# The leftover keys of eight attention heads in one exponential, in a fused decoder layer

**Profile.** The page is one execution under the profiler, slowest core; times in us unless marked ns, Lnnn a source line. Parts: engine busy times, 40 slices in busy tenths (PEclk is TensorE's granted clock), DMA queues, the critical chain, the costliest instruction groups (busy, mean ns, idle before and its releaser), DMA issues.

```text
span 2145.5 us, 43467 instructions
## 1 busy us (share of the span) xinstructions
PE 1971.7 (92%) x11070; PEld 1054.7 (49%) x11070; DVE 1715.4 (80%) x3253; ACT 1509.0 (70%) x4264; POOL 754.0 (35%) x1070
## 2 busy tenths in 40 slices
PE   7989898999999999999999998899739999999994
PEld 3545455322322233222322232333539999999994
DVE  5889976799999999999999999999535555555554
ACT  4655565899999999999999999999403333233333
POOL 0112112244444444444444441142443333333332
PEclk9989989999999999999999999999859999999997
DMA  4111104966768676766768576854632222222225
GB/s 159 45 44 74 59 25 110 218 119 101 130 115 130 133 102 130 124 121 120 112 134 139 107 134 128 150 93 96 181 107 35 37 37 37 36 36 36 37 37 169
DMA packets 135743, 211.13 MB, mean 98 GB/s; under 512 B 41146, under 2 KB 104378, under 8 KB 134474
## 3 DMA queue, kind: packets, MB, share of 16 engines
q1 hardware_dynamic: 107864, 150.18, 38.3%
q0 software_dynamic: 26240, 59.00, 10.4%
q10 hardware_dynamic: 1554, 1.05, 0.2%
HBM read 136.40 MB, written 73.74 MB: 98 GB/s over the span
## 4 chain that ended last, share of the span: by engine, by line
PE 44%; ACT 25%; issue 14%; DVE 11%; DMA 3%; SPq 2%; POOL 1%; ACTq 1%; DVEq 0%; POOLq 0%
ACT w_all L1892 20%; PE psum L2142 12%; PE psum L2152 11%; PE psum L673 7%; DVE neg_max L1731 7%; PE psum L1545 4%; PE psum L1489 3%; POOL list_all L341 1%; PE psum L1511 1%; DMA vst<-v_all 1%; PE psum L2129 1%; ACT w_all L1028 1%; PE psum L700 1%; PE psum L1516 1%; DVE stats L2346 0%
## 5 line engine op out<-in xcount | busy, mean ns | idle before, releaser
L1892 ACT ACTIVATE w_all<-psum,neg_max 128x512 f32<-128x512 f32 x1632 | 1093.3, 789 | 21.6 <-DVE neg_max L1731 18.8
L1731 DVE TENSOR_REDUCE neg_max<-psum 128x1 f32<-128x512 f32 x1600 | 981.2, 678 | 13.2 <-PE psum L1545 9.9
L1545 PE MATMUL psum<-qst,kst 96*128 96x512 bf16 x1536 | 465.0, 384 | 48.3 <-ACT w_all L1892 39.5
L1892 ACT ACTIVATION_READ_ACCUMULATOR w_all<-psum,neg_max 128x1 f32 x1632 | 505.3, 310 | 0.0
L2191 ACT ACTIVATE hid<-psum,b 128x128 f32<-128x128 f32 x568 | 161.9, 368 | 383.0 <-PE psum L2142 352.8
L1489 PE MATMUL psum<-w_all 128*32 128x512 f32 x3072 | 410.2, 607 | 1.6 <-DVE w_all L1749 1.1
L1545 PEld LDWEIGHTS psum<-qst,kst 96*128 96x128 bf16 x1536 | 120.5, 97 | 539.2 <-ACT w_all L1892 487.9
L1799 POOL TENSOR_TENSOR w_all<-vst,inv 128x64 f32<-128x64 f32 x384 | 108.2, 290 | 581.3 <-DVE inv L1646 580.5
L2142 PE MATMUL psum<-xst,w 128*128 128x128 f32 x2272 | 267.3, 276 | 0.0
L2142 PEld LDWEIGHTS psum<-xst,w 128*128 128x128 f32 x2272 | 261.5, 193 | 0.1
L2152 PE MATMUL psum<-area,hid 128*128 128x256 f32 x1136 | 256.9, 379 | 0.0
(11 more groups left out here) (234 smaller groups left out, 2020.9 us busy)
## 6 DMA issues: line engine op xcount, KB each, us to landing
kst<-k_parts SPq DMA_DIRECT2D x384, 112.0 KB
k_parts<-spare POOLq DMA_DIRECT2D x52, 336.0 KB, 4.0
w_all<-in_W SPq DMA_DIRECT2D x16, 1024.0 KB
area<-in_ctxT SPq DMA_DIRECT2D x16, 896.0 KB, 4.8
qst<-q_parts SPq DMA_DIRECT2D x192, 64.0 KB
v_all<-area POOLq DMA_DIRECT2D x13, 896.0 KB, 4.7
vst<-v_all SPq DMA_DIRECT2D x31, 224.0 KB
q_parts<-spare POOLq DMA_DIRECT2D x24, 256.0 KB, 3.0
```

The source lines that it names most:

```text
L1545: pe.matmul(psum[:, 2 * sbuf + i, :], kst[:, h, j, t * P:(t + 1) * P], qst[:, h, j, :], start=True, stop=True).then_inc(scores_ready, 1)
L1731: v.tensor_reduce(neg_max[:, sbuf, i:i + 1], psum[:, 2 * sbuf + i], AX_X, ALU.min) \
L1892: act.activation(probs_at[pb][:, j, :], psum[:, 2 * sbuf + i, :], ACT.Exp, bias=neg_max[:, sbuf, i:i + 1], scale=-1.0, accum_out=sums[:, t ...
```

**Timings so far.**

| | before |
|---|---|
| median of three runs | 2155.55 us |
| the profiled execution's own time | 2147.36 us |
| its span | 2145.5 us |
| TensorE busy | 1971.7 us (92%) |
| VectorE busy | 1715.4 us (80%) |
| ScalarE busy | 1509.0 us (70%) |
| GpSimd busy | 754.0 us (35%) |
| exponentials of the attention (line 1892) | 1632 |
| row maxima of full and 64-key tiles (line 1731) | 1600 |

**Task.**

```python
def _L0_xattn_ref(queries, keys, values, Wq, bq, Wk, bk, Wv, bv, Wo, bo):
    N, L, _ = queries.shape          # 8, 512
    S = keys.shape[1]                # 1601
    H, D = (16, 16)
    q = (queries @ Wq + bq).reshape(N, L, H, D)
    k = (keys @ Wk + bk).reshape(N, S, H, D)
    v = (values @ Wv + bv).reshape(N, S, H, D)
    sm = jnp.einsum('nlhd,nshd->nlhs', q, k) / math.sqrt(D)
    sm = jax.nn.softmax(sm, axis=1)  # over the queries, not the keys
    attn = jnp.einsum('nlhs,nshd->nlhd', sm, v).reshape(N, L, H * D)
    return attn @ Wo + bo
```

**Change tried.** The last keys of both halves of a round (eight heads) are scored together, as a third group behind the two groups of the second half's first tile (tile 13). GpSimd copies them beforehand from the loaded keys into a small zeroed tile, `odd_keys`, one column for each half, after tiles 0 and 9 of its own loop; eight matmuls in four groups of 32 rows write one PSUM bank, accumulating the two halves. One maximum, one exponential (into a buffer of its own, `odd_probs`) and one column of sums follow; the products with the values are as many as before and read `odd_probs`. The last tile of each half (12 and 25) has one group of two exponentials left. Loads of queries and keys signal on a semaphore apart from those of values: TensorE waits for the first alone, GpSimd for the second before it scales the values of a half's first tile. The staging of projected keys moves to another place in SBUF, with waits on GpSimd for it.

```diff
-                sp.dma_start(qst[at, h], qd).then_inc(heads_loaded[h], 16)
+                sp.dma_start(qst[at, h], qd).then_inc(queries_loaded[h], 16)
...
-                at = ODD_AT[j]
+                at = ODD_AT[j] + h
...
-            score_buf = [k % SCORE_BUFS for k in range(N_SUB - 1)] + [1]
+            score_buf = [k % SCORE_BUFS for k in range(N_SUB - 1)] + [None]
+            ODD_TILE, ODD = ST - 1, 2
+            def subs_of(tile):
+                if tile == ODD_TILE:
+                    return [(0, 2 * tile)]
+                if tile == ODD_TILE + 1:
+                    return [(0, 2 * tile - 1), (1, 2 * tile), (ODD, 2 * tile + 1)]
+                if tile == N_TILE - 1:
+                    return [(0, 2 * tile)]
+                return [(0, 2 * tile), (1, 2 * tile + 1)]
...
+                    if sub == ODD:
+                        pe.wait_ge(odd_placed, 2 * (it + rounds_on) + 2 + ODD_BASE)
+                        pe.wait_ge(exp_done, head_free(k, 0, it))
+                        for j in range(GH):
+                            for g in range(2):
+                                last = pe.matmul(psum[ODD_AT[j]:ODD_AT[j] + PAD, 2 * sbuf, :], odd_keys[:, g, j, :],
+                                                 qst[:, g, j, :], start=g == 0, stop=g == 1)
+                        last.then_inc(scores_ready, 2)
+                        return
...
-                            pe.wait_ge(heads_loaded[h], LOADS * (it + rounds_on + 1))
+                            pe.wait_ge(queries_loaded[h], QUERIES_BASE[h] + QUERY_LOADS * (it + rounds_on + 1))
...
                         scores(tile, 1, h, t, it)
+                        scores(tile, ODD, h, t, it)
...
                 def scale_values(tile, it):
                     h, t = divmod(tile, ST)
                     pb = prob_buf[tile]
+                    if t == 0:
+                        wait_alone(pool, (heads_loaded[h], VALUE_LOADS * (it + 1)))
...
+                def place_odd(tile, it):
+                    if tile in PLACE_AT:
+                        g = PLACE_AT.index(tile)
+                        at = (ST - 1) * P + TAIL
+                        wait_alone(pool, (queries_loaded[g], QUERIES_BASE[g] + QUERY_LOADS * (it + 1)))
+                        pool.tensor_copy(odd_keys[:, g, :, g:g + 1], kst[:, g, :, at:at + 1]).then_inc(odd_placed, 1)
+                PLACE_AT = (0, 9)
```

More of the change, by code:

```diff
@@ L386, in load_queries_keys @@
                         .rearrange("(b r) (g j d) s -> r g b d j s", r=2, g=G, j=GH)[r, g, b]
-                    sp.dma_start(kst[at, h, :, r * SU:(r + 1) * SU], kd).then_inc(heads_loaded[h], 16)
+                    sp.dma_start(kst[at, h, :, r * SU:(r + 1) * SU], kd).then_inc(queries_loaded[h], 16)
         def load_values(sp, b, g):
@@ L486, in decoder_layer @@
             weights_loaded, more_loaded, pos_loaded = sem("weights_loaded"), sem("more_loaded"), sem("pos_loaded")
+            queries_loaded = (weights_loaded, more_loaded)
             (kz_ready, gh_ready, bh_ready, gate_z_ready, pv_ready, bw_z_ready, kv_ready, mix_out_ready, mix_stats_ready,
@@ L1159, in unit_v @@
                     if u == 2:
-                        v.wait_ge(heads_loaded[0], LOADS)
+                        v.wait_ge(heads_loaded[0], VALUE_LOADS)
                     for j in js:
@@ L1330, in decoder_layer @@
             inv = sb("inv", [P, N_TILE, GH])
-            k1_out = spare[:, 0:2 * PARTS * KC].rearrange("p (i n s) -> p i n s", i=2, n=PARTS)
+            k1_out = w1_all[:, E - 1].rearrange("p c h -> p (c h)")[:, 0:PARTS * KC].bitcast(BF16) \
+                .rearrange("p (i n s) -> p i n s", i=2, n=PARTS)
+            odd_probs = spare[:, 2 * C * L:].bitcast(F32)
+            odd_keys = sb("odd_keys", [STACK, 2, GH, PAD], BF16)
+            odd_placed, ODD_BASE = wo_scaled, 2
             (pads_zeroed, scores_ready, max_ready, exp_done, inv_ready, v_scaled_ready, pv_done,
@@ L1336, in decoder_layer, with heads_of @@
             attn_stored = (sem("attn_stored0"), sem("attn_stored1"))
-            score_buf = [k % SCORE_BUFS for k in range(N_SUB - 1)] + [1]
+            score_buf = [k % SCORE_BUFS for k in range(N_SUB - 1)] + [None]
[8 more added lines that the diff above has]
+                return [(0, 2 * tile), (1, 2 * tile + 1)]
+            def heads_of(tile, sub, i):
+                if tile == N_TILE - 1:
+                    return 3 if i == 1 else 1
+                return 2 if sub == ODD else 1
+            QUERIES_BASE = (16 * len(weights), 16 * len(more_weights))
+            QUERY_LOADS, VALUE_LOADS = 16 * 3 * len(Q_SLOTS), 16 * (4 + GH)
             full_turns = N_TILE % (P_BUFS - 1)
@@ L1474, in attend_sync @@
                     sp.wait_ge(attn_stored[h], 16 * GH * NG // 2 + OPEN)
-            LOADS = 16 * (3 * len(Q_SLOTS) + 4 + GH)
             def attend_tensor(pe):
@@ L1496, in pv @@
                             last = pe.matmul(psum[j * PAD:(j + 1) * PAD, 6, :], v_scaled[:, V_ODD, j, :],
-                                             probs_at[pb][:, 2, :], start=False, stop=True)
+                                             odd_probs, start=False, stop=True)
                     last.then_inc(pv_done, 1)
@@ L1521, in scores @@
                 def scores(tile, sub, h, t, it):
-                    k = 2 * tile + sub
-                    sbuf = score_buf[k % N_SUB]
-                    if t == ST - 1 and sub == 0:
-                        for i in range(2):
-                            pe.wait_ge(exp_done, head_free(k, i, it))
+                    rounds_on, here = divmod(tile, N_TILE)
+                    for n, k in subs_of(here):
+                        if n == sub:
+                            k += N_SUB * rounds_on
+                            break
+                    else:
+                        return
+                    sbuf = score_buf[k % N_SUB]
+                    if sub == ODD:
[6 more added lines that the diff above has]
+                        last.then_inc(scores_ready, 2)
+                        return
+                    for i in range(2):
+                        pe.wait_ge(exp_done, head_free(k, i, it))
+                        if t == ST - 1:
                             for s in range(2):
@@ L1530, in scores @@
                                                  start=True, stop=True)
[L1531 to L1546, removed]
+                        else:
+                            j = 2 * sub + i
+                            last = pe.matmul(psum[:, 2 * sbuf + i, :], kst[:, h, j, t * P:(t + 1) * P],
+                                             qst[:, h, j, :], start=True, stop=True)
+                        last.then_inc(scores_ready, heads_of(here, sub, i))
                 def sum_rows(b, t):
@@ L1719, in tile_step @@
                     if not is_over(tile, it):
-                        for sub in range(2):
-                            k = 2 * tile + sub
+                        rounds_on, here = divmod(tile, N_TILE)
+                        for sub, k in subs_of(here):
+                            k += N_SUB * rounds_on
                             sbuf = score_buf[k % N_SUB]
-                            if tile % ST == ST - 1 and sub == 1:
+                            if sub == ODD:
                                 v.wait_ge(scores_ready, 2 * (N_SUB * it + k) + 2)
@@ L1731, in tile_step @@
                                 v.tensor_reduce(neg_max[:, sbuf, i:i + 1], psum[:, 2 * sbuf + i], AX_X, ALU.min) \
-                                    .then_inc(max_ready, 1)
+                                    .then_inc(max_ready, heads_of(here, sub, i))
                     if tile < LAG:
@@ L1790, in attend_gpsimd @@
                 pool.wait_ge(q_stored, 16 * PARTS * B)
+                pool.wait_ge(x1_stored, 16 * B)
+                pool.wait_ge(k_lo, KJ * FIRST_UNITS)
+                pool.memset(odd_keys[:], 0.0).then_inc(odd_placed, 1)
+                pool.wait_ge(odd_placed, ODD_BASE)
                 def scale_values(tile, it):
@@ L1811, in scale_values @@
                         v_scaled[:, V_ODD, :, 0:DH], vst[:, h, ST].rearrange("p (j d) -> p j d", j=GH),
-                        inv[:, tile, 2:3].rearrange("p (j o) -> p j o", o=1).to_broadcast([P, GH, DH]),
+                        inv[:, ODD_TILE, 2:3].rearrange("p (j o) -> p j o", o=1).to_broadcast([P, GH, DH]),
                         ALU.mult).then_inc(v_scaled_ready, 1)
+                def place_odd(tile, it):
[5 more added lines that the diff above has]
+                PLACE_AT = (0, 9)
                 def scale_rows(b, ts):
+                    if b == 0 and ts[0] == 0:
+                        for i in range(2):
+                            pool.wait_ge(k1_stored[i], 32 * FILLED)
                     if ts[0] == 0:
@@ L1838, in attend_gpsimd @@
                         scale_values(tile, it)
+                        place_odd(tile, it)
                         for p in range(4):
@@ L1851, in attend_gpsimd @@
```

(12 more changed lines are left out.)

**After the run.** Faster: a run takes 0.61% less time than it did.

The changed kernel takes 2138.97 us (median of 6 runs, 2137.34 to 2144.82) against 2154.36 us for the kernel before (6 runs, 2152.58 to 2157.74). The ratio is 0.9939, with a 95% interval of 0.9925 to 0.9953: 15.4 us less between the medians, 10 to 16 us by the interval.

A forecast was written before the change was run, and what follows sets the result against it. ScalarE was taken to set the attention's pace, with VectorE as full; 10.7 us for exponentials + 5 for loads - 2 for tile 13, about 14 us, gave 2142 us, range 2133 to 2153 in 8 cases of 10.

The forecast's parts named there:

- First term: Attention, 16 rounds: one exponential and one row maximum fewer in each saves 16 x 0.67 = 10.7 us.
- Second term: Starts of halves: TensorE's wait for the values, 4.9 + 4.7 us from 560 to 1400, should go; 5 us counted.
- Third term: Tile 13: denser TensorE work, some 3.4 us for five exponentials that take 3.35; 2 us taken off in all.
- without a gap: Around tile 13 TensorE already runs with no pause before the change; for this 2 us were taken off.
- the denser spot: Tile 13, with four score products, a value projection, the odd products and products with values: some 3.4 us.
- The way to a slower kernel: TensorE holding tiles 12 to 16, or late odd keys stalling GpSimd and TensorE: 0.6 us a round, 2165 us; chance 0.09.

**Why the prediction was right, and where a step of it failed.**

It forecast 2142 us, 2133 to 2153; measured were 2138.97 us. The main cause is the one that it named: in the attention ScalarE is busy 278.93 of 280 us, its exponentials start 0.67 us apart, and the change takes one of 102 out of each of 16 rounds. Two runs show it. With the shared exponential alone, TensorE waiting for the values as before, the attention took 1073.5 us from its first product with 64 keys to its last, as in the full change, against 1087.3 before. And with one exponential a round put back on ScalarE alone, VectorE keeping its saving, a filled round (one of the first 13, with projections) went from 67.86 back to 68.44 us, where it was 68.74 before, and the ratio of the times from 0.994 to 0.998.

- **First term, 16 x 0.67 = 10.7 us for the saved exponentials: the right cause, but a round gained more.** A filled round gained 0.88 us instead of 0.67. The exponential put back cost 0.58 of them. The other 0.30 us stayed won with the exponential put back; the separate signals have no part in it, since alone they left a half at 34.37 us. So they belong to the saved row maximum or to the moved score products: a maximum put back alone cost 0.24 us a round. The prediction named VectorE as the second full engine and gave it no term of its own.

- **Second term, 5 us for the wait on the values: the step that failed.** The prediction read 4.9 us on TensorE's matmuls and 4.7 us on its weight loads as two amounts, and put most of ScalarE's 10.7 us of idle time there. The timeline before shows that they are mostly one and the same wait:

```profile
1323.16 1.83 PE L1545 MATMUL psum<-qst,kst 96*128 96x512 bf16 x4 [3.82 <-DMA vst<-v_all]
...
1323.16 0.11 PEld L1545 LDWEIGHTS psum<-qst,kst 96*128 96x128 bf16 x2 [4.73 <-DMA vst<-v_all]
```

  The other three are 0.19 to 0.58 us in length, and the halves that they stand in take 34.37 us like those without. So there was one wait of weight in one execution, 3.58 us of ScalarE, before the second half of the first round without projections. In the changed kernel a wait for keys stands there, 1.91 us of ScalarE; that the last key would take over part of the wait, the prediction had said. The separate signals alone won 3.0 us from the first to the last product with 64 keys and nothing that the time shows (0.9989, 0.9973 to 1.0005), and without them the shared exponential kept its full gain. Beside the shared exponential this term is about nil.

- **Third term, 2 us lost where the odd products now stand (tile 13): not found.** The half with tile 13 in it takes 34.30 us for 51 exponentials, 0.673 each, and the other one 33.56 for 50, 0.671: at most 0.1 us a round. The eight odd products took the 0.6 us that were guessed, and the timeline of the changed kernel lists no wait of ScalarE in the first 25 halves. TensorE had a little room there, which the prediction's "without a gap" missed; this is the kernel before:

```profile
837.69 0.39 PE L1545 MATMUL psum<-qst,kst 96*128 96x512 bf16 x1 [0.26 <-ACT w_all L1892]
```

  That the banks ahead of ScalarE bridge the denser spot, with one exponential less in tile 12 and one more in tile 13, is likely, but no run shows it.

- **The way to a slower kernel, late keys that stall GpSimd: the wait came, the cost did not.** GpSimd waits 15.6 us in 12 places between 560 and 1400 for keys ahead of its copies. Eleven of them are 0.7 to 1.2 us, and the filled rounds stay at 67.86 us; at 698.77 us, for one, the copy starts 3.6 us before the odd products that read it. The twelfth, 5.8 us, ends as TensorE's own wait for the same keys does, before the second half of the first round without projections.

The sum, 13.7 us, came out 1.7 us short of the measured gain of 15.4 us. That it came so close is partly luck: the terms for the loads and for the denser tile, 5 - 2 = 3 us, were hardly there, and the rounds gave about as much more than the first term, 16 x 0.88 = 14.1 us (an estimate from the filled rounds) for 10.7.

The Trainium skill, in "Perfetto Trace Analysis", section "Identifying the Most-Contended Engine", says to take the engine with the highest occupancy for the bottleneck. The trace agrees, by a hair: 278.93 us for ScalarE against 278.05 for VectorE, and of work added to each alone more came back for the first, 0.58 of 0.67 us a round against 0.24 of some 0.6.

The Trainium skill, in "ScalarE: Activation LUTs", section "What ACT_TABLE_LOAD costs", gives an activation of this form 280 ns and 0.833 ns an element, with an overlap of 93 ns back to back. For 512 elements that is an estimate of 0.61 us, and 9.8 us for sixteen. Measured were 0.671 us from one exponential to the next. In the trace of the changed kernel the read of the sum starts 0.57 us behind its exponential, and the next exponential 0.09 us behind the read; the measurement decides.

**What to carry to other kernels.**

Where two engines are both over 99% busy, the profile can't say which one sets the pace: put one instruction back on each alone, in a kernel that is otherwise the changed one, and compare how much comes back. Compare over a stretch that repeats: with the exponential put back the whole attention grew by 10.73 us, about what 16 would cost, but only 6.97 of these lay in the repeating rounds, where twelve of them stood. Price an instruction by the distance between starts (0.67 us here), not by its mean duration, which rose from 789 to 834 ns while the kernel became faster. Before waits of two rows are added, see in the timeline whether they are the same moment; and look for what a wait of another engine cost in the idle time of the slowest one.

**What the runs showed that was not expected.**

The filled rounds of one execution are alike (67.85 to 67.87 us in the first twelve of the changed kernel), but the time up to the first product with 64 keys, where the attention's first half ends, differs from execution to execution. In the profile before and in that of the separate signals alone it is reached at 422.6 and 422.2 us; in the four with the shared exponential at 427.6 to 431.6 us, although the change adds there only a small zeroing, the first copy of odd keys and waits on GpSimd. The granted clock of TensorE differs too: from 360 to 372 us it is 1.00 in the first two and 0.72 to 0.86 in the other four. These are the stretches in the kernel before and in the changed one:

```profile
360.00:372.00 12.00, 10.32 (x50) 8.52 (x49) 7.29 (x24) 3.60 (x7) 2.93 (x2) 1.00 0.51 114
```

```profile
360.00:372.00 12.00, 12.00 (x51) 10.22 (x51) 6.80 (x22) 3.94 (x9) 2.49 (x2) 0.83 0.24 81
```

At 1.00 TensorE is at its upper level, 2.4 GHz, and has pauses; at 0.83 it spent part of the stretch at the lower one, 1.2 GHz, and is busy throughout. The next load of context was then issued at 367.92 instead of 364.92 us, and VectorE waited 16.70 us instead of 12.29 for the store of the values.

Which of these causes the other stays open, and so does whether the change has a part in it. Chance is likely: the two profiles with the early start are of executions 6 to 7 us below the median of their kernel (2147.36 for 2154.36 us, 2143.07 for 2149.40), the other four of executions from 1.6 us below theirs to some 7 above. That fits a difference between executions of the same kernel, and one of this size. If the change has a part, some of its gain is given back there, and the measured 15.4 us hold that already.
